# Four stages in one block, and no identity products on TensorE from the first mixture on

## What was changed

The four stages share one block. What the ends of blocks ordered is now ordered by semaphores: `words_ready` (the table is written), `w1_lo_ready` and `w2_lo_ready` (the low parts of the weights are written), `summed` (the shared experts' sums are written), and SyncE's wait for `out_stored` ahead of the loads of pair attention. All blocks get `no_gpsimd_drain=True`. The eight ends of the slabs are read into registers of SyncE together, and not one ahead of each padding store. The `idle_products` of the first mixture (8), of pair attention (19 and 28) and of the second mixture (8) are gone; the 12 of feed forward stay.

```diff
-def store_padding(sp, rt, routed_rows, stored):
+def store_padding(sp, nc, rt, routed_rows, stored):
+    ends = nc.values_load_multi_w_load_instructions(rt.slab_ends[0:1, 0:E], engines=[mybir.EngineType.SP], min_val=0,
+                                                    max_val=E * SLAB - P)[1]
     for e in range(E):
-        end = sp.value_load(rt.slab_ends[0:1, e:e + 1], min_val=e * SLAB, max_val=e * SLAB + T)
-        sp.dma_start(routed_rows[bass.ds(end, P), :], rt.padding[:]).then_inc(stored, 16)
+        sp.dma_start(routed_rows[bass.ds(ends[e], P), :], rt.padding[:]).then_inc(stored, 16)
...
-    dve.tensor_copy(rt.words[:], rt.words_f[:])
+    dve.tensor_copy(rt.words[:], rt.words_f[:]).then_inc(words_ready, 1)
...
-    dve.scalar_tensor_tensor(rt.clear_at[:, 1:ROUTED], ..., ALU.mult, ALU.add)
+    dve.scalar_tensor_tensor(rt.clear_at[:, 1:ROUTED], ..., ALU.mult, ALU.add).then_inc(words_ready, 1)
...
 def feed_forward_stage, first_mixture_stage, pair_attention_stage, second_mixture_stage:
-        with nc.Block() as block:
...
 pair attention, sync:
+            for k in range(BUFS):
+                sp.wait_ge(out_stored[k], 16 * ((ROUTED + BUFS - 1 - k) // BUFS))
                 load_part(0, 0)
...
 pair attention, gpsimd:
                 scatter(3)
-                pool.wait_ge(scattered, 16 * NT * TOP)
...
 pair attention, tensor:
-                idle_products(pe, ident, x_ps[0][:], 19)
                 turn_first(0, 0)
...
                 count(3, (logits_read, 4))
-                idle_products(pe, ident, x_ps[0][:], 28)
...
 first mixture, gpsimd / scalar / tensor:
+            pool.wait_ge(words_ready, 1)
                 of = experts(nc, rt, mybir.EngineType.Pool)
+            pool.wait_ge(summed, SUMMED)
...
+            act.wait_ge(words_ready, 1)
                 of = experts(nc, rt, mybir.EngineType.Activation)
...
-                idle_products(pe, ident, u_ps[1][:].rearrange("p m g n -> p (m g n)"), 8)
+            pe.wait_ge(words_ready, 1)
                 of = experts(nc, rt, mybir.EngineType.PE)
+            pe.wait_ge(summed, SUMMED)
+            pe.wait_ge(w1_lo_ready, E)
...
 second mixture, gpsimd / vector / tensor:
+            pool.wait_ge(words_ready, 2)
...
+            dve.wait_ge(words_ready, 2)
                 of = experts(nc, rt, mybir.EngineType.DVE)
...
+            pe.wait_ge(words_ready, 1)
                 of = experts(nc, rt, mybir.EngineType.PE)
-                idle_products(pe, ident, o_ps[1][:], 8)
+            pe.wait_ge(w_lo_ready, E)
...
 attention, the stage ahead of it, and the small set-up block behind it:
-        with nc.Block() as block:
+        with nc.Block(no_gpsimd_drain=True) as block:
...
+            with nc.Block(no_gpsimd_drain=True) as block:
                 with first:
                     ...
                     feed_forward_stage(nc, block, ...); first_mixture_stage(nc, block, ...)
                 with ExitStack() as second:
                     ...
                     pair_attention_stage(nc, block, ...); second_mixture_stage(nc, block, ...)
```

More of the change, by code:

```diff
@@ new lines, in _, with quantise, turned_z, turned_x @@
+        @block.scalar
+        def _(act):
+            def quantise(g, half):
+                act.wait_ge(scale_ready, g + 1)
+                for t in (2 * half, 2 * half + 1):
+                    last = act.activation(v[g % VBUFS][:, t, :], v[g % VBUFS][:, t, :], ACT.Identity, scale=z_scale[g][:, t:t + 1],
+                                          bias=shift[:, 0:1])
+                last.then_inc(t_ready, 1)
+            def turned_z(g, half):
+                p = 2 * g + half
+                act.wait_ge(z_turned, p + 1)
+                wait(act, f_ready, p - 1)
+                act.activation(zT[p % 2][:], zt_ps[:], ACT.Identity, bias=shift[:, 1:2]).then_inc(zT_ready, 1)
+            def turned_x(g, c):
+                if c == 0:
+                    wait(act, logits_ready, g - 1)
+                    wait(act, lo_ready, DC * (g - 1))
+                    if g < HALVES:
+                        act.wait_ge(w_lo_ready, g + 1)
+                act.wait_ge(x1_turned, DC * g + c + 1)
+                act.activation(x1T[g % 2][:, c, :], x_ps[:], ACT.Copy).then_inc(x1T_ready, 1)
+            def high(g, c):
+                act.wait_ge(x1T_ready, DC * g + c + 1)
+                act.activation(xT_hi[:, c, CW * g:CW * g + CW], x1T[g % 2][:, c, :], ACT.Copy).then_inc(hi_ready, 1)
+            def rows_of(g):
+                act.wait_ge(x1_ready, 2 * g + 2)
+                act.activation(rt.all_rows[:, GROUP * g:GROUP * (g + 1), 0:D], xs[:, GROUP * g:GROUP * (g + 1), :], ACT.Copy).then_inc(rows_copied, 1)
+            def exponentials(b):
+                act.wait_ge(logits_read, b + 1)
+                act.activation(gate[:], gate[:], ACT.Exp).then_inc(exp_ready, 1)
+            def shared_high(i):
+                act.wait_ge(raw_in[i], 16)
+                act.activation(w_hi[i][:], raw[i], ACT.Copy).then_inc(w_hi_ready, 1)
+            def routed_high(e):
+                act.wait_ge(w1_in[e // 2], 32)
+                act.activation(w1_hi[:, e, :], w1[:, e, :].bitcast(F32), ACT.Copy).then_inc(w1_hi_ready, 1)
+            def slopes(s):
+                act.wait_ge(up_ready, s + 1)
+                wait(act, h_ready, s - 1)
+                act.activation(slope[s % 2][:], g_ps[banks(s)], ACT.Copy, scale=LEAKY).then_inc(slope_ready, 1)
+            def hidden_high(s):
+                act.wait_ge(h_ready, s + 1)
+                wait(act, down_ready, 2 * (s // HALVES - HBUFS // HALVES + 1))
+                act.activation(h_hi[s % HBUFS][:], h[s % 2][:], ACT.Copy).then_inc(h_hi_ready, 1)
+            def sums(x, half):
+                p = 2 * x + half
+                act.wait_ge(down_ready, p + 1)
+                if p == GROUPS:
+                    act.wait_ge(stored, 16)
+                act.activation(yacc[:, 2 * p:2 * p + 2, :], o_ps[outputs(p)], ACT.Copy).then_inc(summed, 1)
+            act.wait_ge(shift_set, 1)
+            routed_high(0)
+            quantise(0, 0)
+            shared_high(0)
+            routed_high(1)
+            quantise(0, 1)
+            turned_z(0, 0)
+            routed_high(2)
+            quantise(1, 0)
+            turned_z(0, 1)
+            quantise(1, 1)
+            shared_high(1)
+            routed_high(3)
+            routed_high(4)
+            turned_z(1, 0)
+            routed_high(5)
+            turned_z(1, 1)
+            quantise(2, 0)
+            quantise(2, 1)
+            turned_x(0, 0)
+            turned_x(0, 1)
+            high(0, 0)
+            high(0, 1)
+            turned_z(2, 0)
+            turned_x(1, 0)
+            routed_high(6)
+            exponentials(0)
+            turned_x(1, 1)
+            turned_z(2, 1)
+            quantise(3, 0)
+            high(1, 0)
+            quantise(3, 1)
+            rows_of(0)
+            rows_of(1)
+            high(1, 1)
+            exponentials(1)
+            turned_x(2, 0)
+            turned_z(3, 0)
+            turned_x(2, 1)
+            slopes(0)
+            rows_of(2)
+            high(2, 0)
+            turned_z(3, 1)
+            hidden_high(0)
+            slopes(1)
+            exponentials(2)
+            turned_x(3, 0)
+            high(2, 1)
+            hidden_high(1)
+            routed_high(7)
+            slopes(2)
+            slopes(3)
+            turned_x(3, 1)
+            high(3, 0)
+            sums(0, 0)
+            exponentials(3)
+            rows_of(3)
+            hidden_high(2)
+            high(3, 1)
+            slopes(4)
+            hidden_high(3)
+            slopes(5)
+            sums(0, 1)
+            sums(1, 0)
+            hidden_high(4)
+            sums(1, 1)
+            hidden_high(5)
+            slopes(6)
+            slopes(7)
+            hidden_high(6)
+            hidden_high(7)
+            sums(2, 0)
+            sums(2, 1)
+            sums(3, 0)
+            sums(3, 1)
@@ L901, in pair_attention_stage @@
+def pair_attention_stage(nc, block, sbuf, psum, sem, aps, keep, routing, routed_rows, parts, out):
+    xs, yacc, ident, power4, w2, w2_hi, w_in, w_used, scattered, ln2_w, ln2_b, first, first_in, w_proj, done_sems, out_stored, words_ready, w_lo_ready = keep
     rt = routing
@@ new lines, in _, with power, add_part, weights_low @@
+        @block.gpsimd
+        def _(pool):
+            def power(norm, g):
+                pool.wait_ge(var_ready[norm], g + 1)
+                pool.tensor_tensor(rstd[norm][g][:], rstd[norm][g][:], power4, ALU.pow).then_inc(rstd_ready[norm], 1)
+            def add_part(g, k):
+                n = TOP * g + k
+                pool.wait_ge(parts_in[n % PARTS], 32 * (n // PARTS + 1))
+                pool.wait_ge(first_added, g + 1)
+                pool.tensor_tensor(tiles_of(yacc, g), tiles_of(yacc, g), part[n % PARTS], ALU.add).then_inc(second_added, 1)
+            def weights_low(s):
+                e = SPLIT[s]
```

(263 more changed lines are left out.)

2241 lines of the change are left out of this document (926 added, 1315 removed).

## The computation

```python
x = x + ternary_linear(attention(x, ...))             # stage "feed forward"
m = routed_experts_1(x, top 2 of 8) + shared_experts(x)   # stages "feed forward" and "first mixture"
a = m + proj(attention over the 2 batch entries(layernorm(m)))  # stage "pair attention", per position
l = layernorm(a)
x = x + a + sum over top 2 of 8 of gate * gelu(l @ w1) @ w2    # router in "pair attention", experts in "second mixture"
```

## The kernel as it stood

| | before |
|---|---|
| median of 3 runs | 1131.75 us |
| the profiled execution: its own time / its span | 1133.35 us / 1131.5 us |
| PE busy | 969.5 us (86%) |
| DVE busy | 811.2 us (72%) |
| ACT busy | 735.7 us (65%) |
| POOL busy | 645.6 us (57%) |
| mean granted TensorE clock (1 is full speed) | 0.917 |

### Profiler output for the unedited kernel

The page is one execution under the profiler, slowest core; times in us unless marked ns, Lnnn a source line. Parts: engine busy times, 40 slices in busy tenths (PEclk is TensorE's granted clock), DMA queues, the critical chain, the costliest instruction groups (busy, mean ns, idle before and its releaser), DMA issues. The chain is left out here.

```text
span 1131.5 us, 22953 instructions
## 1 busy us (share of the span) xinstructions
PE 969.5 (86%) x6304; PEld 842.6 (74%) x6304; DVE 811.2 (72%) x2312; ACT 735.7 (65%) x1651; POOL 645.6 (57%) x756
## 2 busy tenths in 40 slices
PE   7899999999999999999998486588566766499995
PEld 5588888888888989888886375587444555399995
DVE  7579899898998989988897985345248866044442
ACT  2378888888888989999895652145315541266662
POOL 3377788666776666655552745236624568145443
PEclk8889999999999999999998697899768787699998
DMA  8166556566666666666561213424285123244453
GB/s 301 36 187 200 171 177 190 163 198 170 177 177 185 196 178 206 180 172 203 173 201 44 96 56 115 143 78 146 75 293 213 38 87 124 64 64 78 79 85 37
DMA packets 110550, 162.85 MB, mean 144 GB/s; under 512 B 15993, under 2 KB 84089, under 8 KB 109402
## 3 DMA queue, kind: packets, MB, share of 16 engines
q1 hardware_dynamic: 99272, 142.16, 42.1%
q0 software_dynamic: 10560, 19.18, 7.5%
q10 hardware_dynamic: 594, 0.04, 0.0%
HBM read 110.63 MB, written 25.53 MB: 120 GB/s over the span
## 5 line engine op out<-in xcount | busy, mean ns | idle before, releaser
L2167 POOL TENSOR_SCALAR probs<-probs,inv_sum 128x1024 f32<-128x1024 f32 (+3 forms) x128 | 301.3, 2367 | 174.4 <-DVE inv_sum L2318 174.4
L2300 DVE TENSOR_TENSOR pT_lo<-t_ps,pT_hi 128x512 fp32r<-128x512 f32 (+1 forms) x320 | 202.4, 633 | 21.4 <-ACT pT_hi L2195 20.7
L2213 ACT ACTIVATE probs<-probs,neg_max 128x1025 f32<-128x1025 f32 (+7 forms) x256 | 197.6, 772 | 30.6 <-DVE neg_max L2278 29.3
L2382 PE MATMUL t_ps<-ident,probs 128*128 128x128 f32 x1152 | 179.6, 274 | 1.1 <-DVE pT_lo L2300 1.1
L2402 PE MATMUL o_ps<-pT_hi,values 128*128 128x256 f32 x576 | 174.8, 323 | 5.3 <-DVE pT_lo L2300 3.5
L2195 ACT ACTIVATE pT_hi<-t_ps 128x512 fp32r<-128x512 f32 (+1 forms) x320 | 175.3, 549 | 5.4 <-PE t_ps L2382 2.2
L2278 DVE CUSTOM_DVE_ANT_0 probs<-s_ps,bias_set,neg_null 128x512 f32<-128x512 f32 (+3 forms) x256 | 164.2, 642 | 3.7 <-PE s_ps L2351 1.6
L2382 PEld LDWEIGHTS t_ps<-ident,probs 128*128 128x128 f32 x1152 | 141.7, 141 | 31.2 <-DVE pT_lo L2300 3.1
L2403 PE MATMUL o_ps<-pT_lo,values 128*128 128x256 f32 x576 | 150.3, 281 | 0.0
L2350 PE MATMUL s_ps<-k_hi,q_hilo 128*128 128x512 f32 (+3 forms) x384 | 142.8, 372 | 5.0 <-PEq L2519 1.3
L2351 PE MATMUL s_ps<-k_lo,q_one 128*128 128x512 f32 (+3 forms) x384 | 134.8, 351 | 0.0
(11 more groups left out here) (358 smaller groups left out, 2249.5 us busy)
## 6 DMA issues: line engine op xcount, KB each, us to landing
bias_set<-bias_dram SPq DMA_DIRECT2D x16, 1024.0 KB, 5.7
bias_set<-bias_dram SPq DMA_DIRECT2D x16, 896.0 KB, 5.3
bias_set<-bias_dram SPq DMA_DIRECT2D x16, 768.0 KB, 4.9
bias_set<-bias_dram SPq DMA_DIRECT2D x16, 640.0 KB, 4.6
q_hilo<-q_hi SPq DMA_DIRECT2D x128, 64.0 KB, 2.0
q_hilo<-q_lo SPq DMA_DIRECT2D x128, 64.0 KB, 2.0
q_one<-q_hi SPq DMA_DIRECT2D x128, 64.0 KB, 2.0
bias_set<-bias_dram SPq DMA_DIRECT2D x16, 512.0 KB, 5.5
```

Source lines behind the costliest of these rows:

```text
L2167: last = pool.tensor_scalar(keys, keys, inv_sum[:, x.set, unit, h:h + 1], None, ALU.mult)
L2213: act.activation(p, p, ACT.Exp, scale=-1.0, bias=neg_max[:, x.set, row.unit, h:h + 1], accum_out=row_sum[:, x.set, row.unit, h:h + 1]).the ...
L2300: dve.tensor_tensor(pT_lo[n % 3][:, 0:count, :], t_ps[TURNS["slot", n] % 3][:, 0:2 * P * count].rearrange("p (n q) -> p n q", n=count), pT ...
L2382: last = pe.transpose(t_ps[at % 3][:, P * (2 * m + h):P * (2 * m + h) + P], probs_row(x, row, h)[:, 1 + P * (k + m):1 + P * (k + m) + P], ...
```

## A guess before measuring

Around the change the ends of the blocks, not an engine, bound the kernel. Savings of 11, 3, 10.5 and 1 us (25.5) less clock losses of 4 and 1 us give 20.5 us less: 1111 us, between 1102 and 1121 us.

## Timing with the edit

Change in run time: -2.5%.

The changed kernel takes 1105.16 us (median of 10 runs, 1098.62 to 1108.68); the kernel before took 1133.89 us in the 10 runs beside it. The ratio is 0.9748, 95% interval 0.9722 to 0.9773, that is 28.7 us or 2.5% less. The profiled execution took 1108.21 us, span 1106.4 us, so it is one of the longer ones; it shows 25.1 us of the difference.

A forecast was written before the change was run, and what follows sets the result against it.

The forecast's parts named there:

- Feed forward to first mixture: Last shared sum to first mixture's first transposes: TensorE should start near 725.5 us instead of 736.76 us, 11 us saved.
- First mixture to pair attention: Last scatter's end (818.7 us) to pair attention's first load (823.96 us): 3 us saved, as the scatter still has to land.
- Ahead of the second mixture: Rows' issue to second mixture's transposes: these can run about 2.3 us behind the issue, near 971 us, 10.5 us saved.
- Missing drains elsewhere may give 1 us: Places other than the three stage boundaries: GpSimd drains left out there may save 1 us.
- The clock takes 4 us back in the second mixture: Start of the second mixture: without identity products the first useful matmuls run at half speed, 4 us lost.
- The opposite case: Second mixture: TensorE long at half speed, eight tiles cost 28 us, time about 1135 us; chance of slower 0.04.
- 1 us lost at the start of pair attention: Start of pair attention, where chains of small steps alternate with TensorE: the colder clock may lose 1 us.

## Looking back

### Why the prediction was right, and which terms were off

**The main cause.** The time went out of the ends of the blocks. At such an end all engines wait until the slowest list is done: ahead of the two mixtures SyncE's, which still issues loads (about 0.5 us each, sixteen in 8.5 us), ahead of pair attention GpSimd's. Without products TensorE starts 2.5 to 2.9 us behind the last of the loads; some 0.4 us of that is the end of the block, and most of the rest the reading of the table's words into registers. With one block TensorE reads the words earlier (in the changed kernel while the shared experts' last products still run) and starts when its own data are there. With the blocks kept, but the identity products and GpSimd's drains taken out, the kernel took 1116.48 us, 0.8% less than the kernel before beside it (1125.27 us, ratio 0.9918); the change as a whole gives 2.5% (0.9748). The rest, 1.7% or about 19 us, comes with the one block: its traces show 9.65 us against 0.05 us from the last shared sum to the first mixture's transposes, 6.68 us against 2.31 us from the rows' issue to those of the second mixture, and 2.01 us against 1.59 us ahead of pair attention. That is 14.4 us in the three gaps. The other 5 us (1 to 9 us by the intervals) are not located: feed forward took 105.2 to 109.5 us and pair attention's middle part 122.2 to 126.8 us in the eight traces, with no order that follows the changes. Two more pairs, all four beside the same kernel before (1128.42 us), have the one block as their difference. With the products in and the drains out it is 1123.29 us with four blocks and 1104.61 us with one (ratios 0.9963 and 0.9777, 1.9% apart). With the products out and the drains in it is 1121.41 and 1108.88 us (0.9933 and 0.9839, 0.9% apart), although the drain at the end takes 4.5 us longer in the one block (7.74 us against 3.24 us).

**Feed forward to first mixture: 11 us forecast, 13.0 us measured.** The prediction put TensorE's start near 725.5 us, behind the rows, the sums and the words. It was 726.02 us, although the sums themselves ended 2.2 us later in that execution. The forecast left 1.8 us between the last sum and TensorE's start; it was 0.05 us, and TensorE stood still for 0.69 us in all, since it reads the words while its last products of the shared experts run.

**First mixture to pair attention: 3 us forecast, 3.7 us measured, by another mechanism.** The prediction took it for the end of the block. With the blocks kept and only the drains gone, the gap already falls from 5.29 to 2.01 us; 3.3 us of the 3.7 us were GpSimd's drain, which takes 3.25 us there in the trace of the kernel before.

**Ahead of the second mixture: 10.5 us forecast, 10.5 us measured** (12.81 to 2.31 us). Of it 6.3 us go with the eight identity products alone (6.55 us with blocks, without products), and the rest with the block.

**"Missing drains elsewhere may give 1 us": the term that was mis-sized.** At the end of the program it was 3.2 us (7.35 to 4.12 us from the last store's issue to the end). Drains gone alone gave 0.37% (4.2 us); put back into the one block they cost 0.9%, and its trace has 12.00 us instead of 4.12 us behind the last store, 7.74 us of it the drain.

**The clock takes 4 us back in the second mixture: right.** From the first transposes to the last store's issue the stage grew from 142.47 to 145.99 us. TensorE had been idle for 26.8 us, the granted clock was 0.50, the lower of its two levels, and it rose to 1.00 about 9 us after the first useful matmul (0.75 on the mean from 960 to 970 us, that is half of these 10 us at 0.50). With 20 identity products in the wait for the rows the clock was full at the start, and the stage took 142.86 us; in all eight traces the stage takes 142.5 to 142.9 us with the clock full at its start and 144.2 to 146.0 us without. The Trainium skill, "TensorE: Matmul & The Clock Gate", section "What's actually happening", says that the throttled state is the default and that activity releases it; these traces agree (0.50 behind 26.8 us without a matmul, 1.00 behind the first matmuls of the stage).

**The first mixture: a price that the forecast did not have.** It grew by 2.3 us (81.91 to 84.20 us). With eight products ahead of it, it takes 80.7 to 81.9 us in three traces, without them 82.3 to 84.3 us in five; the clock is part of that, and how large a part was not separated.

**The opposite case, that TensorE stays at half clock for eight tiles and the time ends near 1135 us,** did not come: the cold stretch lasted 8.8 us, less than three tiles at 3.4 us each. (Eight such tiles are 27 us, not the 28 us that the forecast took.)

**1 us lost at the start of pair attention: not seen.** The first transposes came 3.3 us sooner behind the first load. Of that 2.15 us were a stall in the trace of before, not an effect shown to belong to the change: VectorE's shift of four numbers took 2.31 us while GpSimd added a tile, and 0.16 us where the two missed each other; the stall is in two of the eight traces, both with four blocks. The other 1.2 us are not explained.

**What the forecast had not in it.** The identity products, put back into the one block, make no difference that can be told (0.9777, interval 0.9735 to 0.9819, against 0.9748, 0.9722 to 0.9773): what eight of them cost ahead of the first mixture (3.6 us) the mixture behind them gives back (80.71 us instead of 84.20 us), in part through a higher clock. The joint reading of the eight slab ends brought nothing that the traces show either. In feed forward the padding stores were issued from 713.34 us, 6.2 us behind the ends' writing (before 706.37 us, 1.1 us behind it), and done within 4.4 instead of 10.5 us; the rows followed at 723.35 us, and TensorE's last wait was for the sums.

In sum 1111 us was forecast and 1105.16 us measured, inside the range of 1102 to 1121 us; the saving was 28.7 us instead of 20.5 us. Of the 8.2 us between them, 2.2 us are the drain at the end of the program, 2.0 us the end of feed forward and 0.7 us that of the first mixture; 2.3 us that the first mixture lost stand against them. The rest lies in stages that differ from one execution to the next, and is not put down to a cause.

### What to carry to other kernels

Look for the stretches in which every engine's idle time ends with "issue" or with a sequencer and not with data: between two blocks they are as long as the slowest queue's last work, here a row of DMA issues that nobody needs yet, and a semaphore for each real dependence takes them out. Whether most of the gain could be had with the blocks kept, by issuing ahead of a block's end only the loads that the first tiles need, was not tried. Products that keep TensorE's clock up cost nothing that shows where TensorE waits anyway, and here they helped only where they lasted until the useful work started. Weigh both for each stage by its own rows: here the one block gave some 19 us, and the clock took 1.4 to 3.5 us back in the second mixture and part of 2.3 us in the first.

### What the runs showed of the hardware that was not expected

GpSimd's drain at the end of a block took longest at the end of the one long block. With four blocks the drain instruction takes 3.17 us behind feed forward's 32 indirect stores, 3.25 us behind the first mixture's 39, 2.67 us behind pair attention's 32 and 3.24 us behind the second mixture's 39; put back into the one block, in which GpSimd has issued 142 of them, it takes 7.74 us. Whether the number of stores sets it was not tried.

The scatter that leads to the second mixture takes longer beside VectorE in each of the eight traces. In the changed kernel, timeline:

```profile
939.10 4.47 DVE L1199 TENSOR_TENSOR w<-w,w_hi 128x2048 fp32r<-128x2048 f32 x2
939.64 4.78 POOL L153 DMA_INDIRECT routed_rows<-rt_rows,rt_rows_at  x1 [0.30 <-issue]
944.72 0.96 POOL L153 DMA_INDIRECT routed_rows<-rt_rows,rt_rows_at  x1 [0.30 <-issue]
```

One scatter instruction takes 4.78 us beside two VectorE subtractions, and 0.96 us once they are done; before the change it was 4.79 us. The Trainium skill, "SBUF — State Buffer", section "SBUF: two separate sides", says that the two engines share a pair of ports as an exclusive lock, and that a VectorE operation with two inputs in SBUF, if it starts first, keeps a GpSimd operation that reads SBUF out until it has ended. The subtractions have two such inputs and start 0.54 us earlier, and the scatter reads its row numbers there; the rows agree, though which of the scatter's accesses waits is not shown. This chain of scatters sets the end of pair attention in both kernels, and the change does not touch it.
